# Reordering three VectorE steps inside each turn of a quantised feed-forward stage

### What does this kernel compute?

```python
x = x + jnp.tanh(g_ffn[0]) * _L0_ffn_ref(_layernorm(x, axis=-1), w1, conv_w, conv_b, w2)

def act_quant(x):
    scale = 127.0 / jnp.clip(jnp.max(jnp.abs(x), axis=-1, keepdims=True), 1e-05)
    return jnp.clip(jnp.round(x * scale), -128, 127) / scale
...
h = bit_linear(x, w1)                                   # 512 -> 2048
h = depthwise_conv1d(h.transpose(0, 2, 1), conv_w, conv_b)   # three taps
h = jax.nn.silu(h.transpose(0, 2, 1))
return bit_linear(h, w2)                                # 2048 -> 512
```

### Which lines change?

In VectorE's program of one turn, the rounding of group 3 of batch b-1 moves ahead of row tile 3 of batch b+1, the maximum over the magnitudes of group 1 moves from ahead of that row tile to behind its statistics, and the scaling of pair 6 moves ahead of the layer norm's scaling. No instruction is added or removed, and no other engine's program is touched.

```diff
                 if front:
                     row_tile(b + 1, 2, rows)
                 scaled(b, 5)
-                magnitude(b, 1)
+                if back:
+                    rounded(b - 1, 3)
                 if front:
                     row_tile(b + 1, 3, rows)
                     ln.aggregate(dve, rows)
-                if back:
-                    rounded(b - 1, 3)
+                magnitude(b, 1)
+                scaled(b, 6)
                 if front:
                     ln.scale(dve, b + 1, rows)
-                scaled(b, 6)
                 if front:
                     lead.row_maxima(dve, XN, rows)
                 scaled(b, 7)
```

### Where does the old version spend its time?

How to read it: one execution, slowest core, us unless ns; L and a number is a source line. 1 busy time by engine, 2 the same in 40 slices (tenths; PEclk the granted TensorE clock), 3 DMA queues, 4 the chain that set the end, 5 groups by cost and what they waited for, 6 DMA issues and landing times. The chain is left out here.

```text
span 2548.7 us, 40730 instructions
## 1 busy us (share of the span) xinstructions
PE 2326.8 (91%) x16307; PEld 1545.2 (61%) x16348; DVE 1390.9 (55%) x1717; ACT 1060.3 (42%) x1228; POOL 607.2 (24%) x213
## 2 busy tenths in 40 slices
PE   8899999999999987899999779999878999999989
PEld 6655554555555544455555346766656888888867
DVE  7665646556555444777777567677534222222235
ACT  5445445454454442555555544444433222211223
POOL 0045546455464651000000013323210000000000
PEclk9899999999999988999999989999988999999989
DMA  9410101101010103111111221222231000000046
GB/s 299 183 40 12 50 10 48 43 11 47 10 49 11 42 30 113 45 51 50 55 56 34 69 79 58 73 81 77 93 115 55 33 33 33 33 18 32 17 165 215
DMA packets 102014, 163.73 MB, mean 64 GB/s; under 512 B 16996, under 2 KB 39524, under 8 KB 99102
## 3 DMA queue, kind: packets, MB, share of 16 engines
q1 hardware_dynamic: 95918, 150.82, 17.9%
q10 hardware_dynamic: 6000, 11.54, 1.2%
HBM read 112.63 MB, written 49.71 MB: 64 GB/s over the span
## 5 line engine op out<-in xcount | busy, mean ns | idle before, releaser
L1152 DVE TENSOR_REDUCE att_mx<-att_sn 128x2 f32<-128x1024 f32 x196 | 239.8, 1223 | 150.8 <-PE att_sn L961 148.9
L1061 ACT ACTIVATE att_num<-att_st 128x2048 f32<-128x2048 f32 x128 | 240.5, 1879 | 148.2 <-PE att_st L942 89.6
L865 POOL TENSOR_TENSOR att_es<-att_es,att_num 128x2048 f32<-128x2048 f32 x64 | 294.6, 4604 | 15.0 <-ACT att_num L1061 8.7
L861 POOL TENSOR_TENSOR att_es<-att_num 128x2048 f32<-128x2048 f32 x32 | 145.8, 4557 | 366.0 <-PE att_pj L922 341.6
L2541 ACT ACTIVATE rec_ga<-rec_g,rec_bg 128x512 f32<-128x512 f32 x84 | 57.1, 687 | 309.2 <-PE rec_g L2442 309.2
L2442 PE MATMUL rec_g<-weights_a_h,row_weights_h 128*128 128x512 f32 x384 | 153.6, 400 | 14.0 <-ACT rec_ga L2541 11.1
L2442 PE MATMUL rec_g<-weights_a_l,row_weights_h 128*128 128x512 f32 x384 | 152.1, 396 | 0.0
L2442 PE MATMUL rec_g<-weights_a_h,row_weights_l 128*128 128x512 f32 x384 | 151.8, 395 | 0.0
L562 POOL TENSOR_TENSOR ffn_ln_rstd<-ffn_ln_var,ffn_ln_power 128x4 f32<-128x4 f32 x8 | 22.0, 2755 | 464.0 <-DVE ffn_ln_var L584 464.0
L1475 PE MATMUL ffn_h<-ffn_xqt,ffn_w 128*128 128x512 bf16 x486 | 116.3, 382 | 16.3 <-DVE ffn_hs L1736 12.8
L2063 POOL TENSOR_TENSOR xat_pr<-xat_e,xat_rd 128x1232 f32<-128x1232 f32 x32 | 72.9, 2278 | 244.2 <-DVE xat_rd L2266 237.5
(11 more groups left out here) (407 smaller groups left out, 5800.6 us busy)
## 6 DMA issues: line engine op xcount, KB each, us to landing
rows<-in_x SPq DMA_DIRECT2D x16, 1024.0 KB, 5.4
rows<-x SPq DMA_DIRECT2D x16, 1024.0 KB, 5.2
rows_b<-in_fside_BxSxS SPq DMA_DIRECT2D x8, 1024.0 KB, 7.9
heads<-att_o SPq DMA_DIRECT2D x32, 256.0 KB, 2.3
weights_b_l<-heads SPq DMA_DIRECT2D x8, 1024.0 KB, 5.3
x<-ffn_xr SPq DMA_DIRECT2D x32, 256.0 KB, 2.1
xat_xr<-x SPq DMA_DIRECT2D x8, 1024.0 KB, 5.2
out_x<-x SPq DMA_DIRECT2D x8, 1024.0 KB, 8.8
```

Source lines behind the costliest of these rows:

```text
L861: pool.tensor_tensor(ES[:], E[0][:], E[1][:], ALU.add).then_inc(s_sum, 1)
L865: pool.tensor_tensor(ES[:], ES[:], E[k][:], ALU.add).then_inc(s_sum, 1)
L1061: act.activation(E[k][:], st_ps[:], ACT.Exp, scale=SCALE).then_inc(s_exp, 1)
L1152: dve.tensor_reduce(MX[c % 2][:, m // 2, 2 * DH * (m % 2):2 * DH * (m % 2) + DH + 1:DH], sn_ps[:], AX, ALU.max, negate=True).then_inc(s_ma ...
```

### How fast was the old version?

| | before |
|---|---|
| median of 3 runs | 2549.83 us |
| profiled execution | 2550.44 us |
| its span | 2548.7 us |
| PE busy | 2326.8 us (91%) |
| DVE busy | 1390.9 us (55%) |
| ACT busy | 1060.3 us (42%) |
| POOL busy | 607.2 us (24%) |
| granted TensorE clock, mean | 0.968 |

### Faster or slower?

The kernel now needs 0.51% less time.

| | before | after | after, over before |
|---|---|---|---|
| median of 5 runs | 2549.83 us | 2536.84 us | 0.9949, 95% interval 0.9934 to 0.9963 |
| profiled execution | 2550.44 us | 2534.9 us | |
| its span | 2548.7 us | 2533.1 us | |
| PE busy | 2326.8 us | 2324.6 us | |
| DVE busy | 1390.9 us | 1391.2 us | |

A forecast was written before the change was run, and what follows sets the result against it. TensorE was taken to set the pace where the change acts, with turns every 60 us. Terms -8.4 (six turns), -1.0 (turn 7) and +1.8 (turn 0) gave -7.6 us: 2542.2 us, range 2538.5 to 2546.5.

The forecast's parts named there:

- The two waits: TensorE waits 0.29 us in the second product's first row tile and 0.97 us at pair 7; both were to go.
- the price of a turn: Pair 7 starts 1.3 to 1.4 us earlier in each of six turns with both neighbours: 8.4 us gained.
- Turn 7: Without row tiles, it gains about 1 us, since the rounding and pair 6 come sooner there too.
- Turn 0: Norm's scaling (1.91 us) behind pair 6 delays pair 7's scaling and the convolution: about 1.8 us lost.
- The way to a slower time: Norm's scaling delays pair 7's scaling and last convolution 1.8 us every turn: some +6 us, 2556 us; slower 0.06.

### Why was the forecast wrong in size and right in kind?

**The main cause.** TensorE sets the pace of the feed-forward, and it waited for VectorE at two places in each of turns 1 to 6: at the 13th matmul of the second product's first tile, for the rounding of the last group, and at the first product's last pair (pair 7), for the scaling of pair 6. The reordering removes both. Turns 1 to 6 went from 360.6 to 350.5 us in the profile, 10.1 of the 13.0 us, at a granted clock of 1.00 in both. In every one of six executions with the change in these turns they took 350.5 to 350.7, where the kernel before had 360.6 and 360.7. Turn 7 gave another 1.6 us, and turn 0 lost 1.65. With the scaling of pair 6 moved alone the six turns took 6.8 us less, and with the rounding and the magnitudes moved alone 8.0 us less.

**The two waits were the right ones; the price of a turn was the step that failed.** The forecast let the second product's first tile end, without its wait, at 1381.4 to 1381.6 in turn 6, and priced a turn at 1.3 to 1.4 us by the distance to pair 7's old start at 1382.82 (those ends give 1.2 to 1.4). It counted 6 x 1.4. The ends were read from modelled ends of matmuls; the tile's start, in the trace of before, gives another figure:

```profile
1377.77 2.75 PE L1527 MATMUL ffn_a<-ffn_w,ffn_sq 128*128 128x512 bf16 x12
```

Sixteen matmuls of that product take 3.45 us from the start of the block to the start of what follows when nothing waits (1371.92 to 1375.37 after). So pair 7 could have started at 1381.22, and 1.6 us were to be had in this turn, not 1.4. In turns 2 to 5 the 13th matmul waited 0.1 us longer than in turn 6, and pair 7 started 5.15 to 5.17 us behind the tile's start: 1.7 us. With the scaling of pair 6 moved alone that distance was 4.04, so the late 13th matmul costs 0.6 us and the late scaling 1.1. Each idle bracket is 0.16 us too short: it begins at the last matmul's modelled end, some 0.38 us behind its start, while the next one can start 0.22 us behind it. Six turns at 1.69 us in place of 1.4 are 1.7 us more.

**Turn 7.** The forecast gave it about 1 us, since the rounding and the scaling of pair 6 both come sooner there. It measured 1.6 us, and of the two only the rounding counted. This is the 13th matmul there, before:

```profile
1438.79 1.04 PE L1527 MATMUL ffn_a<-ffn_w,ffn_sq 128*128 128x512 bf16 x4 [1.21 <-ACT ffn_sq L1646]
```

The rounding came later against TensorE's stream, which has no attention output to compute in this turn. Pair 7 then followed without a wait, and with the scaling of pair 6 moved alone this part took 74.1 us, as before. From the tile's start to pair 7's the time went from 4.84 to 3.45 us, which is 1.4 of the 1.6; the other 0.24 us was the granted clock in the convolution of group 1 (4.93 us at 0.66, 4.68 at 0.70).

**Turn 0.** The forecast was a loss of 1.8 us, as the norm's scaling would stand behind that of pair 6 and delay pair 7's scaling. Measured were 1.65 us from the start of the first product's pair 1 to that of the last convolution, and the loss is real: with the old order put back in turn 0 the stretch took 39.17 us, as it did before (39.19), and not 40.84. The reason holds too. With the scaling of pair 6 moved alone, and GpSimd's power at its old 1.02 us, the loss was the same 1.66. What the forecast did not see is that the magnitudes' new place would cost as much by itself: with pair 6 in its old place and the magnitudes behind the row tile, pair 7 was 1.6 us late, as the magnitudes and GpSimd's power, which took 2.99 us beside them, held up the norm's scaling. With the whole change this costs nothing more, since the power ends (1020.13 + 2.99) just as pair 6 is ready to be scaled, at 1023.12. In the full turns it costs nothing either, as there the rounding ran beside the power before, at 2.99 us.

**The way to a slower time** was that the norm's scaling delays pair 7's scaling by 1.8 us in every turn, as in turn 0. It did not come about in the full turns: there the row maxima, behind which pair 7 is scaled, ended 0.23 us behind pair 7's product.

**The sum and the range.** With the measured terms the sum is -10.1 us, 2539.7 us, inside the stated range of 2538.5 to 2546.5; the median was 2536.84. The remaining 2.9 us do not lie in the rows of the code that was moved. In the first execution after, the cross-attention took 4.6 us less between its first and last score product than before and the output stage 2.4 us less. The views by stretch (busy us of PE, PEld, DVE, ACT and POOL, then the granted clock, the DMA share and GB/s) for these two stages (the second from the end of the recurrence's products), before:

```profile
1505.70:1866.60 360.90, 319.42 (x2577) 239.67 (x2580) 250.25 (x311) 166.13 (x252) 115.66 (x47) 0.95 0.23 76
...
2429.50:2548.70 119.20, 104.91 (x433) 84.14 (x432) 61.69 (x40) 34.14 (x25) 0.00 (x0) 0.94 0.58 203
```

and after:

```profile
1497.30:1853.70 356.40, 317.13 (x2577) 237.74 (x2580) 250.27 (x311) 166.27 (x253) 115.72 (x47) 0.96 0.23 77
...
2416.30:2533.10 116.80, 102.62 (x432) 82.39 (x432) 61.71 (x40) 34.09 (x25) 0.00 (x0) 0.96 0.59 207
```

The same work, VectorE's and ScalarE's busy times alike, at a higher granted clock. In eleven profiled executions of these kernels the length of the cross-attention went with its granted clock: 338.6 us at 0.98, 341.4 to 342.5 at 0.97, 343.2 to 345.3 at 0.96 or 0.95. The unchanged kernel before had 343.2 and 345.3 us in its two executions, and the three of the whole change had 338.6, 343.4 and 341.4; its three ratios were 0.9949, 0.9934 and 0.9961. The forecast had no term for this spread, and its range reached 3.7 us below its middle, which could hold either the turns priced too low or the spread, not both.

**What stays open.** The ratio of 0.9934 (0.9921 to 0.9946) is below the 0.9960 of the change's own rows, and the third ratio is not. That the new turn 0 helps later stages found no support: alone, with the other turns as before, it took 1.0004 (0.9994 to 1.0014). The output stage took 123.1 to 123.2 us in five executions (the three of the whole change, the pair moved alone, and the old turn 0 with an added delay of 1.7 us) and 125.4 to 125.5 in the six others, with nothing between. The difference is the granted clock of the first 26 us behind the recurrence's products, before and after:

```profile
2429.50:2455.90 26.40, 17.35 (x58) 13.73 (x58) 8.85 (x11) 4.66 (x6) 0.00 (x0) 0.74 0.10 27
...
2416.30:2442.70 26.40, 17.41 (x67) 13.98 (x68) 8.85 (x11) 4.63 (x6) 0.00 (x0) 0.87 0.11 32
```

It was 0.74 in all six and 0.87 in all five, and TensorE got through nine matmuls fewer in the same time: those at the lower level of 1.2 GHz followed each other every 0.43 us in place of 0.23. What chooses between the two, no run here shows: neither the order in turn 0 nor the length of the turns does it alone. Whether turn 0's 1.65 us reach the end stays open as well. With the change and the old turn 0 the ratios were 0.9964 and 0.9953, amid the three of the whole change, and over all timed executions the whole change had the lower median, 2536.95 us of 16 against 2540.41 of 11, where the rows of turn 0 ask for a higher one.

### What carries over to other kernels?

Price a wait of a pipelined TensorE by starts: the distance from one block's start to the next with nothing in the way, taken from another place in the same trace, against the distance where it waits. In turn 6 the idle brackets gave 1.26 us for what was worth 1.6; turns 2 to 5 had 1.7, so look at more than one turn. Where one program text serves first, middle and last turns, work each kind out for itself: the magnitudes, put beside GpSimd's power, were free in the middle turns and by themselves cost 1.6 us in the first, and the late scaling cost nothing in the last. And judge a change of a few us by the period of the turns it touches, which repeated to 0.3 us here over six turns, before the whole time, which did not.

### What did the runs show of the hardware?

- A power of 128x4 on GpSimd took 1.02 us with VectorE idle beside it (in turn 0 of the six executions whose turn 0 has the magnitudes in their old place), and 2.98 to 3.02 us when it started just behind a 2.28 us VectorE operation on two SBUF operands (everywhere else in this stage); it ended some 0.9 us after that operation did (1369.48 + 2.98 against 1369.32 + 2.28). The Trainium skill, "GPSIMD Engine Reference", section "Key points", says that GpSimd shares its SBUF interfaces with VectorE and contends with VectorE instructions that have two SBUF inputs; the trace agrees, and VectorE's next step, which waits for the power, started only then (1022.57 us in turn 0 where the magnitudes ran beside it).
- Behind 3.42 us of idle TensorE the next convolution took 3.40 us in three executions and 4.80 in two, with the same instructions: the granted clock of the stretch was 1.00 in the one and 0.64 in the other, part of it at 1.2 GHz in place of 2.4. The Trainium skill, "TensorE: Matmul & The Clock Gate", section "What's actually happening", says that the clock's monitor runs free of the kernel and that one kernel varies from run to run by it. The runs here agree on the variation, with spans of 2548.7 and 2554.8 us for the same program at mean granted clocks of 0.968 and 0.965; what the monitor does, they do not show.
- Unwaited, 16 matmuls of 128x512 in bf16 went by in 3.45 us from start to start, 0.216 us each, though the trace gives each a length of about 0.38. The Trainium skill, "TensorE: Matmul & The Clock Gate", section "Wait — 56ns, not 53.3ns?", has 215.7 ns for this width at the higher clock; the trace agrees.
